# A fused conditioning and attention kernel: the first stage reordered, with filler products at its waits

### Which function is being tuned?

```python
# stage 0: x is (16, 256, 256), c is (16, 256), w_proj is (512, 256)
cq = _activation_quant(c)                 # per row: round(c * 127 / max|c|) / scale
wq = _weight_quant(w_proj)                # scale = 1 / clip(mean|w|); clip(round(w * scale), -1, 1) / scale
emb = einsum('btc,dc->btd', cq, wq) + b_proj
scale, shift = split(emb, 2)
x = rmsnorm(x, rms_weight) * (1.0 + scale) + shift
# stage 1
shift, scale = split(cond @ ada1_w + ada1_b, 2)
h = layer_norm(x, ln1_g, ln1_b) * (1.0 + scale) + shift
q, k, v = h @ wq + bq, h @ wk + bk, h @ wv + bv
x = x + attention(rotary(q), rotary(k), v, mask) @ wo + bo
shift, scale = split(cond @ ada2_w + ada2_b, 2)
h = layer_norm(x, ln2_g, ln2_b) * (1.0 + scale) + shift
return x + gelu(h @ ff_w1 + ff_b1) @ ff_w2 + ff_b2
```

### Which lines change?

TensorE's fillers now start with the matrix of ones alone and stand at every wait of the first stage, in the numbers of `WARM`. The sum over the weights moves ahead of all bias work: ScalarE takes its half of the absolute sum first, and VectorE no longer lowers the bias row ahead of it. Of the bias row, VectorE lowers the embedding's part between the two ternary halves, and GpSimd lowers the part for queries and keys in two instructions. The bias product closes the embedding's sum where it opened it before. The transposed condition is no longer loaded (`condT`) but turned by TensorE from the row that is there already. The embedding of the first sequence goes ahead of the first modulation, and that of the second sequence goes behind the turning of the first. ScalarE splits `w2` later, between the stacks. Two fillers instead of five stand ahead of each of three early stacks, and "turn" has eight instead of six.

The diff, with the two hunks that only declare semaphores left out and the context cut:

```diff
@@ -72,7 +72,7 @@
-WARM = {"mean": 10, "turn": 6, "affine": 3, "modulation": 2, "stacks": 5, "turn2": 6, "hidden": 5}
+WARM = {"start": 28, "sum": 2, "condition": 4, "rows": 1, "ada": 6, "turn": 8, "affine": 3, "modulation": 2, "stacks": 2, "turn2": 6, "hidden": 5}
 def build(nc, x_in, cond, cond_t, mask, wproj_t, rows_early, rows_late, vecs, bias_row, rope, ident_in,
@@ -158,6 +158,7 @@
...
         row = early(R_BV, 1)
+        brow_neg = rot[0:BIAS_ROWS, 0, 0]
         h_raw = xh[:].rearrange("p t n -> p (t n)").rearrange("p (b k n) -> p b k n", b=NB, k=KD)
@@ -285,7 +288,6 @@
...
             load_x(0)
-            sp.dma_start(condT[:], cond_t.rearrange("(k p) b -> p k b", p=P)).then_inc(ld["cond"], 16)
             load_ada(0, ada1_in)
@@ -308,9 +310,9 @@
...
             gp = nc.gpsimd
+            gp.memset(ones_r[:].bitcast(F32), 1.0).then_inc(zeroed, 1)
             pool.dma_start(brow, bias_row.to_broadcast([BIAS_ROWS, 4 * D])).then_inc(ld["brow"], 16)
             gp.memset(lower_row[:], -1.0).then_inc(row_chosen, 1)
-            gp.memset(ones_r[:].bitcast(F32), 1.0).then_inc(zeroed, 1)
             gp.memset(all_ones[:], 1.0).then_inc(zeroed, 1)
@@ -416,6 +418,10 @@
             inverse_rms(0)
+            pool.wait_ge(brow_rounded, 2)
+            gp.tensor_scalar(brow_neg, brow_r[:, brow_qk].bitcast(F32), lower_row[:], None, ALU.mult).then_inc(brow_turned, 1)
+            pool.wait_ge(brow_turned, 1)
+            gp.tensor_tensor(brow_r[:, brow_qk], brow_neg, brow[:, brow_qk], ALU.add).then_inc(brow_qk_ready, 1)
             pool.wait_ge(w_upper["qkv"], 1)
@@ -534,7 +540,7 @@
...
                     act.wait_ge(wqk_lower_pool, 1)
-                    act.wait_ge(brow_ready, 2)
+                    act.wait_ge(brow_qk_ready, 1)
                 nc.scalar.activation(prob[:, G % 2, h], score_bank(G, h), ACT.Exp, scale=1.0 / float(np.sqrt(HD))).then_inc(exped, 1)
@@ -546,11 +552,12 @@
...
             nc.scalar.activation(exp_pad[:], neg_half[:], ACT.Exp)
+            act.wait_ge(ld["wp"], 16)
+            nc.scalar.activation(wpq[:, 0], wp[:, 0], ACT.Abs, accum_out=w_st[:, 0:1]).then_inc(w_summed, 1)
             act.wait_ge(ld["brow"], 16)
             nc.scalar.copy(brow_r[:, brow_emb], brow[:, brow_emb]).then_inc(brow_rounded, 1)
-            nc.scalar.copy(brow_r[:, brow_qk], brow[:, brow_qk]).then_inc(brow_rounded, 1)
-            act.wait_ge(ld["wp"], 16)
-            nc.scalar.activation(wpq[:, 0], wp[:, 0], ACT.Abs, accum_out=w_st[:, 0:1]).then_inc(w_summed, 1)
+            act.wait_ge(c_turned, 1)
+            nc.scalar.copy(condT[:], s_bank[0][:, 0:KD * NB].rearrange("p (k b) -> p k b", k=KD)).then_inc(c_ready, 1)
             act.wait_ge(cq_turned, 1)
@@ -560,6 +567,7 @@
...
             nc.scalar.copy(rows[:, R_RMS:R_BV], s_bank[0][:, 0:D]).then_inc(rows_ready, 1)
+            nc.scalar.copy(brow_r[:, brow_qk], brow[:, brow_qk]).then_inc(brow_rounded, 1)
             for k in range(KD):
@@ -567,13 +575,15 @@
...
             affine(0, 0, (0,))
-            for i in range(W_QUARTERS):
-                upper_weight("2", i)
             for t in range(NT):
...
             stack(0, range(4))
+            for i in range(2):
+                upper_weight("2", i)
             affine(1, 0, (0, 1))
             stack(0, range(4, 6))
+            for i in range(2, W_QUARTERS):
+                upper_weight("2", i)
             stack(0, range(6, 8))
@@ -635,11 +645,6 @@
                                        in1=wpq[:, :, k * D:(k + 1) * D], op0=ALU.is_gt, op1=ALU.subtract).then_inc(w_quant, 1)
-            def lower_bias(part, cols):
-                dve.wait_ge(brow_rounded, part)
-                v.scalar_tensor_tensor(out=brow_r[:, cols], in0=brow_r[:, cols].bitcast(F32), scalar=lower_row[:], in1=brow[:, cols],
-                                       op0=ALU.mult, op1=ALU.add).then_inc(brow_ready, 1)
             dve.wait_ge(ld["crow"], 16)
@@ -648,9 +653,6 @@
...
             step(v.tensor_scalar(cq_row[:], c_row[:], scale, ROUND, ALU.mult, ALU.add))
-            dve.wait_ge(row_chosen, 2)
-            lower_bias(1, brow_emb)
-            lower_bias(2, brow_qk)
             dve.wait_ge(ld["wp"], 16)
@@ -658,17 +660,21 @@
...
             total, share = s_bank[1][:, 0:1], 1.0 / (2 * D * D)
+            v.tensor_scalar(w_st[:, 1:2], total, share, EPS_Q, ALU.mult, ALU.max).then_inc(w_mean, 1)
             v.tensor_scalar(w_st[:, 4:5], total, -0.5 * share, -0.5 * EPS_Q, ALU.mult, ALU.min).then_inc(w_bounds, 1)
             v.tensor_scalar(w_st[:, 2:3], total, 0.5 * share, 0.5 * EPS_Q, ALU.mult, ALU.max).then_inc(w_bounds, 1)
-            v.tensor_scalar(w_st[:, 1:2], total, share, EPS_Q, ALU.mult, ALU.max).then_inc(w_mean, 1)
             dve.wait_ge(w_bounds, 2)
...
             ternary(0)
-            below_minus_half(1)
             dve.wait_ge(cq_upper, 1)
             v.tensor_tensor(cq_lo[:], cq_raw[:], cq_hi[:].bitcast(F32), ALU.subtract).then_inc(cq_lower, 1)
+            dve.wait_ge(row_chosen, 2)
+            dve.wait_ge(brow_rounded, 1)
+            v.scalar_tensor_tensor(out=brow_r[:, brow_emb], in0=brow_r[:, brow_emb].bitcast(F32), scalar=lower_row[:],
+                                   in1=brow[:, brow_emb], op0=ALU.mult, op1=ALU.add).then_inc(brow_ready, 1)
+            below_minus_half(1)
             ternary(1)
@@ -1005,7 +1011,7 @@
...
                         pe.wait_ge(wqk_lower_pool, 1)
-                        pe.wait_ge(brow_ready, 2)
+                        pe.wait_ge(brow_qk_ready, 1)
                     if b == 1 and t == 0:
@@ -1188,30 +1194,20 @@
...
             def modulation(n, dst, ms=range(2 * KD)):
-                if n == 0:
-                    pe.wait_ge(ld["cond"], 16)
                 pe.wait_ge(ld[f"ada{n}"], 16)
...
                         a = mm(dst[:, m * NB:(m + 1) * NB], ada_sb[n][:, k, m * P:(m + 1) * P], condT[:, k, :], k == 0, k == KD - 1)
-                    if n == 1:
-                        if m == 0:
-                            pe.wait_ge(x1_ready, TT)
-                        keep_warm(WARM["modulation"], mb[2][:, 1])
+                    if n == 1 and m == 0:
+                        pe.wait_ge(x1_ready, TT)
+                    keep_warm(WARM["modulation"], mb[2][:, 1] if n else s2[:, 1, 1])
                 if m == 2 * KD - 1:
                     a.then_inc(mod_done, 1)
-            def start_embedding(b):
-                if b == 0:
-                    pe.wait_ge(brow_ready, 1)
-                for half in range(2):
-                    mm(EMB_BANK[b][half], ones_r[0:BIAS_ROWS, 0:P], brow_r[:, (2 + half) * D:(3 + half) * D], True, False)
-            def embedding(b):
-                for half in range(2):
+            def embedding(b, halves=range(2)):
+                for half in halves:
                     o = EMB_BANK[b][half]
@@ -1219,32 +1215,42 @@
...
                         for k in range(KD):
-                            a = mm(o, cq[:, k, b:b + 1].to_broadcast([P, P]), wq[:, k, half * D:(half + 1) * D],
-                                   False, part == 1 and k == KD - 1)
-                    a.then_inc(emb_done, 1)
+                            mm(o, cq[:, k, b:b + 1].to_broadcast([P, P]), wq[:, k, half * D:(half + 1) * D],
+                               part == 0 and k == 0, False)
+                    if b == 0 and half == 0:
+                        pe.wait_ge(brow_ready, 1)
+                    mm(o, ones_r[0:BIAS_ROWS, 0:P], brow_r[:, (2 + half) * D:(3 + half) * D], False, True).then_inc(emb_done, 1)
+            pe.wait_ge(zeroed, 1)
+            keep_warm(WARM["start"])
             pe.wait_ge(zeroed, 2)
-            keep_warm(WARM["mean"])
+            pe.wait_ge(w_summed_dve, 1)
+            mm(s_bank[1][:, 0:1], all_ones[:], w_st[:, 3:4], True, False)
+            pe.wait_ge(w_summed, 1)
+            mm(s_bank[1][:, 0:1], all_ones[:], w_st[:, 0:1], False, True).then_inc(wsum_done, 1)
+            keep_warm(WARM["sum"])
             pe.wait_ge(ld["const"], 16)
...
             a.then_inc(cq_turned, 1)
-            start_embedding(0)
-            pe.wait_ge(w_summed, 1)
-            mm(s_bank[1][:, 0:1], all_ones[:], w_st[:, 0:1], True, False)
-            pe.wait_ge(w_summed_dve, 1)
-            mm(s_bank[1][:, 0:1], all_ones[:], w_st[:, 3:4], False, True).then_inc(wsum_done, 1)
+            pe.wait_ge(ld["crow"], 16)
+            for k in range(KD):
+                a = nc.tensor.transpose(s_bank[0][:, k * NB:(k + 1) * NB], c_row[:, k * P:(k + 1) * P], ident[0:NB, 0:NB])
+            a.then_inc(c_turned, 1)
+            keep_warm(WARM["condition"])
             pe.wait_ge(ld["rows"], 16)
+            pe.wait_ge(c_ready, 1)
             mm(s_bank[0][:, 0:D], all_ones[0:1, :], row).then_inc(rows_made, 1)
-            modulation(0, s2[:, 0, 0], range(KD))
-            embedding(0)
-            modulation(0, s2[:, 0, 0], range(KD, 2 * KD))
-            start_embedding(1)
-            embedding(1)
```

(14 more changed lines are left out.)

### What did one profiled run look like?

How to read it: one execution, slowest core, us unless ns; L and a number is a source line. 1 busy time by engine, 2 the same in 40 slices (tenths; PEclk the granted TensorE clock), 3 DMA queues, 4 the chain that set the end, 5 groups by cost and what they waited for, 6 DMA issues and landing times.

```text
span 112.0 us, 2126 instructions; the slowest of 8 cores (111.3 to 112.0 us)
## 1 busy us (share of the span) xinstructions
PE 99.4 (89%) x749; PEld 84.8 (76%) x749; DVE 83.1 (74%) x205; ACT 62.6 (56%) x128; POOL 51.0 (46%) x72
## 2 busy tenths in 40 slices
PE   0805999989999899999979989999989999999990
PEld 0604799965999778798758857786858899999990
DVE  1744749799999998869777978988892696659711
ACT  4060680073474557669987997557696790326300
POOL 6990181634538087368912174299370055400000
PEclk9999999999999999999999999999999999999999
DMA  1989989463000000000000000000000000020011
GB/s 29 240 241 282 283 159 292 158 230 148 6 0 0 0 0 3 6 0 3 0 0 6 0 0 0 0 6 0 3 0 0 6 0 0 0 94 6 0 47 47
DMA packets 4816, 6.42 MB, mean 57 GB/s; under 512 B 961, under 2 KB 3396, under 8 KB 4806
## 3 DMA queue, kind: packets, MB, share of 16 engines
q1 hardware_dynamic: 4768, 6.27, 19.0%
q0 software_dynamic: 32, 0.01, 0.1%
q10 hardware_dynamic: 6, 0.00, 0.0%
HBM read 5.76 MB, written 0.52 MB: 56 GB/s over the span
## 4 chain that ended last, share of the span: by engine, by line
PE 61%; ACT 10%; DVE 10%; issue 8%; DMA 4%; POOL 3%; DVEq 0%; POOLq 0%; ACTq 0%
PE s L979 25%; PE mb L979 20%; PE po L979 8%; DMA prob<-in_bias_row 4%; PE s L1060 3%; ACT prob L538 3%; PE mb L1109 2%; DVE xh L730 2%; PE mb L997 1%; DVE h_parts L747 1%; DVE brow_r L640 1%; DVE aff L887 1%; POOL wqkv_lo L422 1%; POOL rin L332 1%; ACT apart L525 1%
## 5 line engine op out<-in xcount | busy, mean ns | idle before, releaser
L807 DVE TENSOR_REDUCE tok_q<-s 128x2 fp32r<-128x512 f32 x32 | 21.7, 687 | 3.3 <-PE s L979 2.8
L538 ACT ACTIVATE prob<-s 128x512 f32<-128x512 f32 x32 | 17.6, 600 | 4.3 <-PE s L979 4.2
L979 PE MATMUL s<-h_parts,w_hi 128*128 128x256 f32 x64 | 12.5, 287 | 0.5 <-DVE h_parts L747 0.5
L979 PEld LDWEIGHTS s<-h_parts,w_hi 128*128 128x128 f32 x64 | 10.1, 188 | 1.2 <-DVE h_parts L747 0.7
L979 PE MATMUL s<-apart,stk_q 128*128 128x256 f32 x48 | 10.4, 301 | 0.7 <-ACT apart L525 0.5
L609 ACT ACTIVATE prob<-s,vec 128x256 f32<-128x256 f32 x16 | 7.1, 472 | 5.2 <-PE s L979 5.2
L979 PE MATMUL po<-prob,val 128*32 128x256 f32 x128 | 9.8, 390 | 0.0
L979 PEld LDWEIGHTS s<-apart,stk_q 128*128 128x128 f32 x48 | 7.4, 189 | 2.7 <-issue 1.6
L979 PE MATMUL mb<-w_hi,stk_q 128*128 128x256 f32 x32 | 9.0, 283 | 0.0
L979 PE MATMUL mb<-w_lo,stk_q 128*128 128x256 f32 x32 | 9.0, 280 | 0.0
L979 PE MATMUL mb<-w_hi,apart 128*128 128x256 f32 x32 | 8.9, 280 | 0.0
(11 more groups left out here) (197 smaller groups left out, 280.6 us busy)
## 6 DMA issues: line engine op xcount, KB each, us to landing
ada_both<-in_ada SPq DMA_DIRECT2D x2, 512.0 KB, 8.8
w_raw<-in_w SPq DMA_DIRECT2D x1, 1024.0 KB, 13.1
wp_both<-in_w SPq DMA_DIRECT2D x1, 1024.0 KB, 6.1
prob<-in_wqkv SPq DMA_DIRECT2D x1, 768.0 KB, 9.0
wp_both<-in_wproj_t SPq DMA_DIRECT2D x1, 512.0 KB, 4.6
X<-in_x SPq DMA_DIRECT2D x2, 256.0 KB, 7.2
rows<-in_rows_late SPq DMA_DIRECT2D x1, 384.0 KB, 9.6
prob<-in_wo SPq DMA_DIRECT2D x1, 256.0 KB, 7.9
```

Of the source, the lines that this page charges most:

```text
L538: nc.scalar.activation(prob[:, G % 2, h], score_bank(G, h), ACT.Exp, scale=1.0 / float(np.sqrt(HD))).then_inc(exped, 1)
L807: v.tensor_reduce(tok_q[:, b, :, head, ROW_MAX:ROW_MAX + 1], s1[:, h % 2], AX.X, ALU.max, negate=True).then_inc(maxed, 1)
L979: return nc.tensor.matmul(o, lhs, rhs, start=start, stop=stop, skip_group_check=True)
```

### How long did it take before?

| What | Before |
|---|---|
| time, median of 3 runs | 117.03 us (115.18 to 117.58) |
| the profiled execution: its own time | 113.9 us |
| the profiled execution: span of its slowest core | 112.0 us |
| TensorE busy | 99.4 us (89%) |
| VectorE busy | 83.1 us (74%) |
| ScalarE busy | 62.6 us (56%) |
| GpSimd busy | 51.0 us (46%) |
| TensorE busy from 2.50 to 9.80 us | 2.52 of 7.30 us |
| TensorE busy from 24.00 to 35.00 us | 10.94 of 11.00 us |
| granted TensorE clock | 1.00 in every stretch, on all cores |

### Faster or slower?

Slower: a run takes 1.3% more time than it did.

The changed kernel is slower, by 1.3%. Over 17 runs of each, taken side by side, it took 115.80 us (114.33 to 118.76) and the kernel before 114.24 us (113.61 to 119.15); the ratio is 1.0131, with a 95% interval of 1.0092 to 1.017. The forecast was 113.0 us, made from a time before of 117.03 us, the median of three runs.

The account below looks back on a forecast made before the run. The prediction took the first stage's chain ahead of the weight sum, not TensorE's load, as the bound. Gains of 3.6 us there and 0.5 at the stacks sum to 4.1, giving 113.0 us, range 110.9 to 115.2.

Parts of the forecast that it names:

- Modulation and second embedding fit beside that: First stage, on TensorE: both were to run beside the wait for the normalised rows, due at about 16.8 us, adding no time.
- the 28 fillers at the start: Start of the first stage, on TensorE: at 0.22 us each they take 6.2 us from about 2.4 us.
- the forecast of 3.6 us: First stage: normalised rows ready at about 16.8 us instead of 20.41, hence 3.6 us earlier.
- The sum over the weights: First stage, on TensorE: starts near 8.6 us at the latest, or near 7.6 at the faster pace, instead of 10.68.
- The prediction's next step: First stage, on VectorE: some 3.5 us for bounds, ternary halves and one bias step, bringing the gain row to about 12.3.
- The normalised rows: End of the first stage's norm: ready at about 16.8 us instead of 20.41, behind query and key weights and GpSimd's work.
- The gain row: First stage, on VectorE: moves from 15.81 to about 12.3 us, no longer waiting 1.36 us for TensorE.
- GpSimd's two bias steps: First stage, queries and keys: an estimated 2.4 us that, with weights landing near 12.7, hold the reciprocal deviation.
- The stacks: Early stacks: nine fillers go, but the fourth needs keys ready at 33.43 and starts at 33.94; at most 0.5 us gained.
- The strongest way to the other side: First stage: transfers and GpSimd's bias work leave under 1 us, eaten by fillers; time stays 117.5 us; within 2%: 0.18.

### Why was the prediction wrong?

**What it said and what came.** It forecast 113.0 us, 4.1 us of gain, 3.6 of them in the first stage. Measured was a loss of 1.3%, 115.80 against 114.24 us. The forecast had started from 117.03 us, the median of three runs, where 17 runs gave 114.24; so the change in time was missed by some 5.6 us and not by 2.8.

**The main cause** is 17 filler products, whose output nobody reads, in TensorE's queue between the first embedding and the turning of the normalised rows, run at TensorE's lower clock of 1.2 GHz. With the new order and none of the new fillers in the first stage the kernel took 0.986 of the time before (0.978 to 0.994, from two executions; 0.993 by the medians of all runs); with those 17 put back it took 1.006 (1.004 to 1.009, from five). With the 24 early fillers too, which is the whole change, it took 1.013 (1.009 to 1.017). On the slowest core of each profiled execution, in us:

| Kernel | rows ready | rows turned | first projection | second sequence's rows | span |
|---|---|---|---|---|---|
| before | 21.2 | 21.86 | 24.06 | 35.30 | 112.0 |
| new order, none of the new fillers in the first stage | 18.7 | 18.92 | 23.74 | 35.18 | 111.6 |
| the same with the 17 put back | 19.9 | 22.78 | 27.02 | 37.13 | 113.6 |
| the whole change | 20.5 | 23.36 | 27.45 | 37.55 | 114.1 |

**The step that failed: "Modulation and second embedding fit beside that".** The prediction priced the 28 fillers at the start and none of the others, and took the norm on VectorE and GpSimd as the stage's last wait. The last wait was TensorE's own queue, twice. The rows were ready at 20.5 us on the slowest core, but TensorE reached them at 23.36. In the modulation 16 two-column products with 8 fillers, and then 8 more, ran from 16.4 to 23.2 us. The prediction had the price in hand, 0.22 us for a filler at the slow pace, and applied it to one group only. Behind the turning, the operands of the first projection were ready at 25.5 us and it started at 27.45, because the second embedding now stood ahead of it. That one is no matter of fillers: with none of the new ones in the first stage the operands were ready at 21.5 us and the projection started at 23.74, so of 2.9 us won at the turning 0.3 were left. This second delay is read from the rows; no run moved the second embedding back. It means that the forecast of 3.6 us would have failed without the 17 fillers as well.

**The sum over the weights: earlier than forecast, and worth little.** It was put at 7.6 to 8.6 us and came at 6.66, since the fillers ahead of it started at 1.10 us and not at 2.4. But the thresholds made from it came only at 8.74, since VectorE stood in the small rounding step ahead of them for 2.94 us. The same step took 0.27 us on the slowest core of the kernel before, where it ran at 8.99 us. GpSimd's large memsets of the key tiles ended at 8.48 us in the kernel before, ahead of the step, and at 8.30 in the changed one, 0.13 us ahead of its end. That VectorE was shut out by those memsets is read from the rows and was not tested. The Trainium skill, page "Trainium Architecture — The Big Picture", section "What this means for kernel authors", says that VectorE and GpSimd share one pair of ports to the on-chip memory as an exclusive lock; the 2.94 us beside the 3.55 us of memsets agree with it. Not every instruction of VectorE was held: the reduction just ahead of that step took 0.69 us beside the same memsets, and 0.67 in the kernel before, where they were all but over. On all cores of the changed kernel, and with none of its new fillers in the first stage, the thresholds came at 8.51 to 8.75 us, however early the weights were summed. The prediction's next step, which counted from 8.6 us, thus had its start right by luck.

**The normalised rows: 16.8 us forecast, 19.77 measured on the slowest core.** The gain row was put at 12.3, without a wait for TensorE, and came at 13.61, after 1.38 us of waiting for the embedding. Without the new fillers in the first stage it came at 12.59, and the rows at 17.96. So about 1.2 us of the miss were there with no filler to blame. GpSimd's two bias steps were put at 2.4 us in all. They took 1.56 and 1.26, and in that kernel GpSimd had next to no gap from 11.3 us to the end of the reciprocal deviation behind them. With the 17 later fillers back the rows came 1.0 us later on most cores, since six of those fillers stand ahead of the second half of the embedding, for which VectorE then waited 1.44 us. The 4 fillers at the condition took 1.21 us at the slow pace and, on the slowest core, pushed the row product to 10.41 us from 9.86, where it stood with the early fillers removed. That is the likeliest source of the last 0.7 points between 1.006 and 1.013; no run took these 4 out alone. With TensorE at the upper clock, in the kernel with the wait behind the sum filled, the rows still came at 18.28 us. So even at its best, the new order turned the rows 2.1 to 2.9 us earlier than the kernel before, not 3.6.

**The stacks: 0.5 us forecast, about 1.1 read.** From the first bias product behind the projection to the second sequence's normalised rows, the kernel before took 9.68 us (25.62 to 35.30) and the changed one 8.61 (28.94 to 37.55) on its slowest core. Fewer fillers and the later split of `w2` both act there and were not separated. In the kernel that kept the upper clock through the first stage and reached this stretch at 23.49 us, it took 9.35, so most of the gain was gone there; why stays open. With none of the new fillers in the first stage, where the first bias product was 0.8 us later than in the kernel before (26.43 us), the slowest core was ahead of that kernel's only behind this stretch, by 0.1 us there and by 0.4 at the end. In the kernel whose clock stayed up through the first stage, three cores then lost it for 3.4 us shortly behind these stacks; with five fillers back, and more ahead of the turning, none did.

**The strongest way to the other side was half seen.** The prediction named fillers eating the gain, at 117.5 us, but tied it to transfers and to GpSimd's bias steps, and gave a loss of over 2% a chance of 0.04. What came, a loss of 1.3%, falls under its 0.18 for within 2%. The mechanism that acted, a full TensorE queue at 1.2 GHz, was visible in the kernel before: TensorE had no gap from 9.8 to 22 us, and its fillers were issued 0.22 us apart there, against 0.13 us at the stacks. The granted clock printed for that kernel is 1.00 throughout and hides it: the weight load of a bias product took 0.28 us at 17.98 us and 0.18 at 25.62, as at granted clocks of 0.50 and 1.00 in the changed kernel.

**The clock.** In the changed kernel TensorE ran at the upper clock when the wait behind the sum began. It was idle for 1.0 to 2.1 us there, and the granted clock then fell to 0.50 at 9.3 to 11.7 us, for 10.2 us on one core, 13.7 on six and 17.1 on the slowest. The Trainium skill, page "TensorE: Matmul & The Clock Gate", section "What's actually happening", says that "the default state is throttled, and activity releases the throttle"; the traces agree, as the first ten fillers of the kernel before took 2.50 us, and 16 of the same products behind the sum, in the kernel with that wait filled, took 2.15. The spans follow the low stretch: 111.0, 112.5 to 112.7 and 114.1 us. Filling that one wait took the ratio from 1.013 to 1.000 (0.996 to 1.004, from five of twelve executions; the other seven took 117.36 us or more). The rise matters as much: with none of the new fillers in the first stage, two cores ran alike up to 20.7 us and ended at 109.2 and 111.6, as the weight load of a bias product took 0.18 us from 20.76 us on in the one and still 0.28 at 26.43 in the other. So the early fillers bought an upper clock of a few microseconds while TensorE had nothing to do, and it was gone when the embedding and the modulation came.

### What carries over to other kernels?

Price every filler at the clock the engine will have when it runs, and ask of each whether it stands in a wait or in a full queue. Here 17 in a full queue at 1.2 GHz cost 1.2 to 2.0% of the time. Another 37, mostly inside waits at 2.4 GHz, left seven of eight cores at 110.8 us or less; the eighth lost its clock early, and three of that kernel's four runs took 115.26 us or more, so fillers of this kind are cheap but did not make the time safe.

Do the same for useful work that is moved: ask what it stood beside, and what it stands ahead of now. The second embedding had filled a wait for the normalised rows; moved behind the turning, it kept the first projection waiting.

A reordering is best measured without its fillers first; here, together with the lighter stacks, it was a gain of 0.7 to 1.4% that nobody would have seen. When a chain is to start earlier, look also at what the other engines do at the new time, since an instruction that took 0.27 us where it stood can take 2.94 us where it is moved to. And check a printed clock against the duration of one weight load of a fixed shape before building on it.
